# A recurrent recommender: n's input products of 15 steps moved to an earlier stretch

### What is the reference?

```python
sess = jnp.concatenate([emb_item[past_interactions_sess], emb_act[past_actions_sess]], axis=2)
pre = jnp.einsum('bti,gi->btg', x, wih) + bih
def step(h, p):                      # one direction, H = 64, 30 steps
    hr = h @ whh[:H].T + bhh[:H]
    hz = h @ whh[H:2 * H].T + bhh[H:2 * H]
    hn = h @ whh[2 * H:].T + bhh[2 * H:]
    r = jax.nn.sigmoid(p[:, :H] + hr)
    z = jax.nn.sigmoid(p[:, H:2 * H] + hz)
    n = jnp.tanh(p[:, 2 * H:] + r * hn)
    h = (1.0 - z) * n + z * h
    return (h, h)
```

### What was edited?

For each of the first 15 steps of chunk 0, TensorE also computes the item's part of n's input for step 29 - S, from the pair that is on chip, into bank 5. ScalarE copies it to SBUF, into room that is free then (four slots of E and part of w1r). Chunk 0's steps 15 to 29 leave those two matmuls out, write only the action's part to PSUM, and VectorE adds that to the kept part before the cell. In the first stretch all steps use bank set 0, where they took turns before; four feature gathers wait until the slots of E have been read.

```diff
+        w1_flat = w1r[:].rearrange("p a t n -> p (a t n)")
+        def n_input(S):
+            k = S - HALF
+            if k < 8:
+                slot = (G_CP, G_LCI, G_CITY, G_POOL)[k // 2]
+                return E[:, slot].rearrange("p t e -> p (t e)")[:, k % 2 * CW:(k % 2 + 1) * CW]
+            return w1_flat[:, (k - 8) * CW:(k - 7) * CW]
...
-        PS_HN, PS_HELP = 3, 7
+        PS_HN, PS_HELP, PS_AHEAD = 3, 7, 5
...
-            return (q % 2 if q < HALF else (c if q < ALONE else (q - ALONE + 1) % 2))
+            return (c if q < HALF else (c if q < ALONE else (q - ALONE + 1) % 2))
...
+            pool.wait_ge(s_t2[0], HALF + 2)
             feature(G_CP, T + NPAST + G_CP, "emb_cp")
+            pool.wait_ge(s_t2[0], HALF + 4)
             feature(G_LCI, T + NPAST + G_LCI, "emb_item")
...
+                if ORDER[q] == (0, 1, 0):
+                    pe.wait_ge(s_nk, HALF)
...
+                made = l == 0 and c == 0 and S >= HALF
                 for f in range(2):
-                    last = nc.tensor.matmul(ps_xn(q)[f * H:(f + 1) * H, :], wx[l][:, f, 2, :], x[f], start=True,
-                                            stop=(l == 1), skip_group_check=True)
+                    if not made:
+                        last = nc.tensor.matmul(ps_xn(q)[f * H:(f + 1) * H, :], wx[l][:, f, 2, :], x[f], start=True,
+                                                stop=(l == 1), skip_group_check=True)
...
-                                         start=False, stop=True, skip_group_check=True)
+                                         start=made, stop=True, skip_group_check=True)
...
+                if q < HALF:
+                    if q:
+                        pe.wait_ge(s_nk, q)
+                    for f in range(2):
+                        last = nc.tensor.matmul(ps[f * H:(f + 1) * H, PS_AHEAD, :], wx[0][:, f, 2, :],
+                                                pair_x(0, S)[1 - f], start=True, stop=True, skip_group_check=True)
+                    last.then_inc(s_na, 1)
                 if q == HALF:
                     h_product(q)
...
                 gates(q)
+                if q < HALF:
+                    act.wait_ge(s_na, q + 1)
+                    nc.scalar.activation(n_input(T - 1 - S), ps[:, PS_AHEAD, :], ACT.Copy).then_inc(s_nk, 1)
...
+                made = l == 0 and c == 0 and S >= HALF
+                xn = n_input(S) if made else ps_xn(q)
+                if made:
+                    dve.wait_ge(s_px[0], S + 1)
+                    dve.wait_ge(s_nk, T - S)
+                    V.tensor_tensor(xn, xn, ps_xn(q), ALU.add).then_inc(s_ns, 1)
...
+                if made:
+                    dve.wait_ge(s_ns, S - HALF + 1)
+                V.tensor_tensor(r[:, c, :], r[:, c, :], xn, ALU.add).then_inc(s_t2[c], 1)
```

More of the change, by code:

```diff
@@ L238, in rec_kernel @@
         s_xc = [sem(f"chunk{c}_last_h_copied") for c in range(C)]
+        s_na, s_nk, s_ns = sem("n_product_ahead"), sem("n_product_kept"), sem("n_input_complete")
         s_start = sem("zeros_ready")
@@ L457, in past_column @@
                     gather(ring[:, k % 4, b // 4, b % 4, :], col(T + k)[:, b:b + 1], d["emb_item"], s_fring[k % 4])
+            pool.wait_ge(s_t2[0], HALF + 2)
             feature(G_CP, T + NPAST + G_CP, "emb_cp")
+            pool.wait_ge(s_t2[0], HALF + 4)
             feature(G_LCI, T + NPAST + G_LCI, "emb_item")
+            pool.wait_ge(s_t2[0], HALF + 6)
             feature(G_CITY, T + NPAST + G_CITY, "emb_city")
+            pool.wait_ge(s_t2[0], HALF + 8)
             feature(G_POOL, T, "emb_item")
@@ L990, in cell @@
                 dve.wait_ge(s_t1, q + 1)
-                V.tensor_tensor(r[:, c, :], r[:, c, :], ps_xn(q), ALU.add).then_inc(s_t2[c], 1)
+                if made:
+                    dve.wait_ge(s_ns, S - HALF + 1)
+                V.tensor_tensor(r[:, c, :], r[:, c, :], xn, ALU.add).then_inc(s_t2[c], 1)
                 dve.wait_ge(s_z[c], M + 1)
```

### Where does the old version spend its time?

One profiled execution on the slowest core, in us unless ns is written; L12 is line 12 of the kernel. 1 busy time (PEld: TensorE's weight loads), 2 busy tenths in 40 slices (PEclk: granted clock), 3 DMA queues, 4 the chain that ended last, 5 costly groups with the idle time before them and its releaser, 6 DMA issues.

```text
span 1092.1 us, 14044 instructions
## 1 busy us (share of the span) xinstructions
PE 979.3 (90%) x4995; PEld 435.4 (40%) x5010; DVE 651.5 (60%) x1126; ACT 485.8 (44%) x695; POOL 385.1 (35%) x373
## 2 busy tenths in 40 slices
PE   1578777899999999999998999787899999999996
PEld 0122222233333222332222222122477777777774
DVE  5143343466666678788789989688764344343441
ACT  0143343465555555666565665688521121121212
POOL 6777777777777376566104000000000000000000
PEclk9988888899999999999998999899999999999998
DMA  7998899999998599889553332233112112111110
GB/s 102 97 79 104 70 70 70 99 93 109 121 80 144 106 101 168 107 125 122 144 152 99 101 106 69 77 96 90 44 42 75 49 41 82 41 53 69 41 46 1
DMA packets 46020, 95.11 MB, mean 87 GB/s; under 512 B 14542, under 2 KB 18058, under 8 KB 45964
## 3 DMA queue, kind: packets, MB, share of 16 engines
q0 software_dynamic: 11520, 23.62, 34.3%
q1 hardware_dynamic: 34444, 70.77, 20.4%
HBM read 77.83 MB, written 15.86 MB: 86 GB/s over the span
## 4 chain that ended last, share of the span: by engine, by line
PE 82%; DVE 8%; ACT 4%; SPq 2%; DMA 2%; issue 1%; DVEq 0%; ACTq 0%
PE ps L645 20%; PE ps L541 20%; PE ps L570 10%; PE ps L579 9%; PE ps L544 9%; PE ps L675 4%; PE ps L498 2%; DVE r L988 2%; DVE r L991 2%; ACT r L757 2%; PE ps L550 2%; PE ps L651 2%; DMA xs<-layer_h_T 1%; PE ps L555 1%; DVE h L1002 1%
## 5 line engine op out<-in xcount | busy, mean ns | idle before, releaser
L424 POOL DMA_INDIRECT ring<-in_emb_item,ids_ok x312 | 320.2, 1026 | 120.8 <-issue 87.8
L988 DVE SCALAR_TENSOR_TENSOR r<-ps,bhh,r 128x512 f32<-128x512 f32 x120 | 90.0, 750 | 233.0 <-PE ps L579 231.3
L541 PE MATMUL ps<-XH,wx 128*64 128x512 f32 x432 | 125.6, 710 | 32.3 <-ACT XH L727 30.6
L570 PE MATMUL ps<-h,wh 64*64 64x512 f32 x928 | 131.6, 617 | 22.1 <-DVE h L1002 22.0
L747 ACT ACTIVATE r<-ps,brz 128x512 f32<-128x512 f32 x120 | 82.4, 687 | 149.3 <-PE ps L570 149.3
L645 PE MATMUL ps<-x_hi,w_lo 128*128 128x512 f32 x330 | 130.5, 395 | 0.0
L645 PE MATMUL ps<-x_hi,w_hi 128*128 128x512 f32 x330 | 128.6, 390 | 0.0
L645 PE MATMUL ps<-x_lo,w_hi 128*128 128x512 f32 x330 | 128.4, 389 | 0.0
L541 PE MATMUL ps<-xs,wx 128*64 128x512 f32 x480 | 120.2, 623 | 7.3 <-ACT xs L771 5.3
L579 PE MATMUL ps<-h,wh 64*64 64x512 f32 x464 | 120.6, 597 | 0.0
L757 ACT ACTIVATE r<-r,bih 128x512 f32<-128x512 f32 x120 | 86.5, 721 | 41.2 <-DVE r L991 41.1
(11 more groups left out here) (145 smaller groups left out, 1139.4 us busy)
## 6 DMA issues: line engine op xcount, KB each, us to landing
xs<-layer_h_T SPq DMA_DIRECT2D x232, 128.0 KB, 2.8
layer_h_T<-h SPq DMA_DIRECT2D x60, 256.0 KB, 9.7
w1r<-in_w SPq DMA_DIRECT2D x16, 960.0 KB, 4.9
ring<-in_emb_item,ids_ok POOLq DMA_INDIRECT x312, 9.4
act_rows<-small_ids SPq DMA_DIRECT2D x28, 128.0 KB, 9.6
w2r<-in_w SPq DMA_DIRECT2D x17, 128.0 KB, 2.2
E<-in_emb_item,ids_ok POOLq DMA_INDIRECT x32, 6.3
xs<-h SPq DMA_DIRECT2D x4, 128.0 KB, 6.0
```

The source lines that it names most:

```text
L424: pool.indirect_dma_start(dst, None, table, bass.IndirectOffsetOnAxis(ap=idx.bitcast(U32), axis=0)).then_inc(done, 16)
L541: nc.tensor.matmul(ps_rz(q, bank)[rows, :], wx[l][:, f, gate, :], x[f], start=True, stop=False, skip_group_check=True)
L570: last = nc.tensor.matmul(ps_rz(q, bank)[rows, :], wh[l][f * H:(f + 1) * H, 0, gate * H:(gate + 1) * H], old[f * H:(f + 1) * H, :], start= ...
L988: V.scalar_tensor_tensor(r[:, c, :], ps[:, PS_HN, :], bhh[:, l, 2:3], r[:, c, :], ALU.add, ALU.mult)\
```

### How fast was the old version?

| what | value |
|---|---|
| time, median of 3 runs (lowest to highest) | 1096.52 us (1096.45 to 1097.48) |
| the profiled execution's own time, its span | 1093.9 us, 1092.1 us |
| TensorE (PE) busy | 979.3 us (90%) |
| VectorE (DVE) busy | 651.5 us (60%) |
| ScalarE (ACT) busy | 485.8 us (44%) |
| GpSimd (POOL) busy | 385.1 us (35%) |
| mean granted TensorE clock | 0.962 |
| an evacuation on ScalarE, L727 128x512, mean | 588 ns |
| an add on VectorE, L991 128x512, mean | 687 ns |

### What was predicted before the run?

It took the first stretch as bound by one serial chain, the second by TensorE. +19 us added and -14 us removed gave +5; with -5 to -8 for the clock, about -1 us: 1096 us, range 1086 to 1103.

### Did it help?

The edit saved 1.5% of the run time.

The changed kernel takes 1080.00 us (median of 3 runs, 1079.89 to 1081.89), where the kernel before took 1096.52 us. The ratio is 0.9851, with a 95% interval of 0.9833 to 0.9868: 1.5% faster. The profiled executions show a smaller step, 1092.1 to 1080.0 us of span, because the one profiled before was quicker than its kernel's median (1093.9 us) and the one after the slowest of its three (1081.89 us). In the page of the changed kernel TensorE's busy time is 959.9 us (before: 979.3), VectorE's 660.6 (651.5) and ScalarE's 492.9 (485.8); the mean granted clock is 0.982 (0.962).

The account below looks back on a forecast made before the run.

Parts of the forecast that it names:

- The second stretch gains 15 pairs of 0.96 us, 14 us.: Second stretch, where TensorE sets the pace: removing the matmul pair from 15 steps saves 15 x 0.96 = 14 us.
- VectorE's new add costs nothing there.: Second stretch: the 0.69 us add fits into the 2.49 us for which VectorE waits for TensorE, costing nothing.
- The added pair and copy cost about 1.26 us a step in the first stretch.: First stretch's serial chain: 0.96 us for the pair, 0.3 us for the later tanh, 15 steps, +19 us.
- the 1.7 us of the fall: First stretch: x products run about 3.4 us at 0.50 of the clock after the gap, costing 1.7 us a step.
- The clock's fall to half speed, which met every step's x products, would miss a fifth to a third of the steps, worth 5 to 8 us.: First stretch: a longer busy part and another period spare some steps the fall, -5 to -8 us, partly given back.
- No other stage changes.: Outside the first and second stretches: the prediction gave no term and no size for any stage.
- The low end of its range, 1086 us: First stretch: the case in which the clock falls in few steps, with a kernel time near 1086 us.

### Why the prediction missed

The kernel before has two stretches of interest: a first one, where one chunk runs alone and a step is one serial chain, and a second one, where two chunks alternate and TensorE is hardly idle (busy for 172.5 of 178.3 us). The change moves a pair of matmuls per step from the second to the first.

- *The second stretch gains 15 pairs of 0.96 us, 14 us.* Right: it went from 178.25 to 164.31 us, 13.9 us less, and with this part alone the kernel took 1082.72 us against 1095.27 us.
- *VectorE's new add costs nothing there.* Right: VectorE still waits 1.11 us for TensorE behind the add.
- *The added pair and copy cost about 1.26 us a step in the first stretch.* Nearly right. At full clock a step takes 9.89 us, where 10.37 us less the 1.7 us of the fall would be 8.7 us, so the price is about 1.2 us: 1.0 us for the pair, and 0.2 us by which TensorE's wait grew. A step with the fall grew by 0.9 us only, from 10.37 to 11.30 us, as a fall costs 1.4 us there.
- *The clock's fall to half speed, which met every step's x products, would miss a fifth to a third of the steps, worth 5 to 8 us.* This is the step that failed, in its size: the fall missed 11 of 14 steps, not a fifth to a third. It met 3 where it had met all 14. The 11 steps that escaped save about 18.7 us at the 1.7 us of a fall that the forecast used (15.5 us by the changed kernel's own steps, 11.30 less 9.89 us). That is the whole price of the added work: the first stretch took 152.38 us in place of 153.93 us. With 18.7 us for the clock the forecast's own sum gives 1082.8 us. The low end of its range, 1086 us, was too high by its own terms as well: if all 14 steps had escaped, 23.8 us would have come back, and the sum would be near 1078 us.
- *No other stage changes.* The forecast had no term for one, and two did. The loss of 5.9 us in the third stretch, layer 1's first, was not foreseen: 160.42 to 166.36 us. It comes with the shorter second stretch, since the run with that part alone has it (166.83 us) and the run with the first stretch's part alone has not (160.09 us). TensorE waited there for a late load, 3.29 us in the changed kernel, which had begun behind stores of 5.60 us in its queue, and its x products behind the wait ran at half clock. The gathers for later features, which paused at the start of this stretch before, now run on through it. That they slow the stores and loads was not tried, and the trace speaks for it only in part: the DMA share was 0.90 against 0.31 in the stretch's first 10 us, but 0.93 against 0.96 in the 10 us in which the loads began late. What makes them slow stays open. Against this loss stand 3.7 us that came back behind the third stretch, in work that is the same in both kernels; in its first part, after waits of the same length (2.66 and 3.3 us), the clock fell in the kernel before and not in the changed one, which is worth 4.4 us. No term stood for that either, and the traces don't show why it is so.

The main cause of the measured 16.5 us is thus this: TensorE's 14 us less in a stretch that it bounds are kept, since the work added in the other stretch, about 1.2 us in each of 15 steps, is paid by the clock. The clock's part is seen in the x products themselves: 1.94 us in 11 of 14 steps, where all 14 took 2.80 to 3.63 us. The two parts were also run one by one. With the work taken from the one stretch, and none added in the other, the kernel took 1082.72 us against 1095.27 us. With the work added in the first stretch, and none taken from the second, it took 1091.76 us against 1095.27 us, and its stretch ran at a granted clock of 0.97 in place of 0.84. With idle time in place of the added matmuls the first stretch's clock was 0.81 and the kernel took 1114.15 us.

What sets how often the fall meets a step stays open. A longer step is not enough: with idle time added a step took 9.64 us at full clock, against 9.89 us with the matmuls, and 13 of 14 fell. TensorE's wait alone does not set it: it grew from 2.3 to 2.5 us in the changed kernel, and the falls became rarer. More busy time is not it alone either: a second added pair left 4 falls of 14 and the kernel at 1108.13 us, in one execution. The Trainium skill says in its page "TensorE: Matmul & The Clock Gate", section "Part 1: The HAM clock gate (the "warmup" mystery)", that the default state is the throttled one and that activity releases it, at 1.2 and 2.4 GHz. The traces agree as far as they go: in the kernel before the x products ran at 0.50 of the clock after waits of 2.3 us, and the work behind them in the same step at 1.00. What decides between a step that falls and one that escapes no run here shows.

### What carries over to other kernels?

Work that is added to a chain where TensorE idles in every step has two prices, one at the clock that it runs at now and one at the clock that it may bring about; count, step by step, how many of the steps run at half clock, since that is the most that can come back (here 14 falls of 1.7 us). Work that is taken from a stretch that TensorE fills is worth its full length, until the next stage waits for something that used to be early. A range that is to hold such a change has to reach to the case in which most of the falls vanish.

### What did the runs show of the hardware that was not expected?

- Adding about 1.0 us of matmuls to a step of 10.4 us made TensorE's total busy time in the stretch smaller, 115.71 us in place of 120.02 us, since 11 of 14 steps no longer ran their x products at half clock.
- The falls came in a regular pattern: every fourth step (starts at 69.81, 110.77 and 151.73 us) in the changed kernel, and at 79.29, 120.32 and 161.32 us with the first stretch alone.
- Waits of nearly the same length had different ends: after 2.30 us the clock fell in every step of the kernel before, after 2.49 and 2.50 us in 3 of 14 steps of the changed one. In layer 1, in the same work, matmuls behind a wait of 3.32 us took 1.98 us in the kernel before, and behind one of 3.33 us 1.09 us in the changed one.
